# Eight-core attention and feed-forward kernel: every array in memory re-laid so that each load reads one contiguous piece per partition

### What does this kernel compute?

```python
x = x + xattn0(layernorm(x), ctx)   # 8 heads of 64, softmax, 4 windows of tokens with 16 keys each
x = x + ffn0(layernorm(x))          # 8 groups of tokens: (x @ W1.T + b1) @ W2.T + b2, no activation
x = x + xattn1(layernorm(x), ctx)   # 16 heads of 16, sigmoid in place of softmax
x = x + ffn1(x)                     # soft mixture: logits xn @ se.T over 1024 slots, dispatch softmax,
                                    # gelu(slots @ w1) @ w2, combine softmax
```

### What does the change do?

The host writes each array in the layout in which it lies on chip: 128 rows, one for each partition, each with all that the partition gets from one load. A load then has one contiguous piece per partition where it had two (`wk0`, `wv0`, `wkv1T`, `wqo1T`, `x`, `w1`, and `fw`), four (`wq0T`, `wo0`) or eight (`slot`, `w2`). So that one part of `fw` is one piece, a part's columns of both matrices now lie side by side in `w12r`, and `bias` and `fuse` address them there. Bytes, order of the loads, waits and arithmetic are the same.

```diff
--- before.py
+++ after.py
@@ -330,23 +330,17 @@
         @block.sync
         def _(sp):
             def load_w(g, k):
-                part = slice(2 * k * D, 2 * (k + 1) * D)
+                part = slice(k * 4 * D, (k + 1) * 4 * D)
                 if g >= 2:
                     sp.wait_ge(w_used, 4 * (g - 2) + k + 1)
                     sp.wait_ge(z_prod, 4 * (g - 2) + k + 1)
-                sp.dma_start(w12r[g % 2][:, :].rearrange("p (w n) -> p w n", w=2)[:, :, part], fw[g, :, :, part]).then_inc(in_w[g % 2][k], 16)
-
-            def ktiles(dst, src, n):
-                return dst[:, :].rearrange("p (k n) -> p k n", k=n), src.rearrange("(k p) n -> p k n", p=P)
-
-            xv = x.rearrange("(t p) d -> p t d", p=P)
-            xsv = xs[:, :].rearrange("p (t d) -> p t d", d=D)
+                sp.dma_start(w12r[g % 2][:, part], fw[g, k]).then_inc(in_w[g % 2][k], 16)
 
             def load_x(g):
-                sp.dma_start(xsv[:, 2 * g:2 * g + 2], xv[:, 2 * g:2 * g + 2]).then_inc(in_x[g], 16)
+                sp.dma_start(xg(g), x[g]).then_inc(in_x[g], 16)
 
             sp.dma_start(pack[:, :], packed).then_inc(in_pack, 16)
-            sp.dma_start(*ktiles(wq0s, wq0T, 4)).then_inc(in_q0, 16)
+            sp.dma_start(wq0s[:, :], wq0T).then_inc(in_q0, 16)
             load_x(0)
             load_w(0, 0)
             load_x(1)
@@ -357,11 +351,11 @@
             load_x(3)
             sp.wait_ge(consts, 3)
             sp.dma_start(z0[0:1, :], fb2).then_inc(in_b2, 16)
-            sp.dma_start(*ktiles(wkv1s, wkv1T, KT)).then_inc(in_kv1, 16)
+            sp.dma_start(wkv1s[:, :], wkv1T).then_inc(in_kv1, 16)
             for k in range(WPARTS):
                 load_w(1, k)
-            sp.dma_start(*ktiles(wqo_f, wqo1T, KT)).then_inc(in_qo, 16)
-            sp.dma_start(*ktiles(slot_s, slot, SM)).then_inc(in_slot, 16)
+            sp.dma_start(wqo_f[:, :], wqo1T).then_inc(in_qo, 16)
+            sp.dma_start(slot_s[:, :], slot).then_inc(in_slot, 16)
 
             def fuse(g, k):
                 if g + 2 < GROUPS:
@@ -397,9 +391,9 @@
             sp.wait_ge(se_lod, 4)
             sp.wait_ge(z_step, 4 * GROUPS)
             sp.wait_ge(b_out, GROUPS)
-            sp.dma_start(*ktiles(w2_f, w2, OC)).then_inc(in_ew2, 16)
+            sp.dma_start(w2_f[:, :], w2).then_inc(in_ew2, 16)
             sp.wait_ge(c_out, GROUPS)
-            sp.dma_start(*ktiles(w1_f, w1, KT)).then_inc(in_ew1, 16)
+            sp.dma_start(w1_f[:, :], w1).then_inc(in_ew1, 16)
 
             ov = out.rearrange("(t p) d -> t p d", p=P)
             for u in range(2):
@@ -419,13 +413,13 @@
 
             def bias(g, k):
 
-                w2g = w12r[g % 2][:, OC * D:]
+                w2k = w12r[g % 2][:, (4 * k + 2) * D:(4 * k + 4) * D]
                 pool.wait_ge(in_pack, 16)
                 pool.wait_ge(in_w[g % 2][k], 16 * (g // 2 + 1))
                 if k == 0 and g >= 1:
                     pool.wait_ge(z_step, 4 * g)
-                v3 = lambda t: t[:, 2 * k * D:2 * (k + 1) * D].rearrange("p (c n) -> p c n", c=2)
-                g_.tensor_tensor(v3(prod), v3(w2g), packs["b1"][:, g * OC + 2 * k:g * OC + 2 * k + 2].unsqueeze(2).to_broadcast([P, 2, D]),
+                pair_of = lambda t: t.rearrange("p (c n) -> p c n", c=2)
+                g_.tensor_tensor(pair_of(prod[:, 2 * k * D:2 * (k + 1) * D]), pair_of(w2k), packs["b1"][:, g * OC + 2 * k:g * OC + 2 * k + 2].unsqueeze(2).to_broadcast([P, 2, D]),
                                  ALU.mult).then_inc(z_prod, 1)
 
             def bias_sum(g, i):
@@ -507,8 +501,8 @@
         @block.scalar
         def _(act):
             a_ = nc.scalar
-            for dst, src, k, there in ((wk0s, wk0, KT, in_k0), (wv0s, wv0, KT, in_v0), (wo0s, wo0, 4, in_o0)):
-                act.dma_start(dst[:, :].rearrange("p (k n) -> p k n", k=k), src.rearrange("(k p) n -> p k n", p=P)).then_inc(there, 16)
+            for dst, src, there in ((wk0s, wk0, in_k0), (wv0s, wv0, in_v0), (wo0s, wo0, in_o0)):
+                act.dma_start(dst[:, :], src).then_inc(there, 16)
             act.dma_start(bo_s[:, :], bo.to_broadcast([P, D])).then_inc(in_bo, 16)
 
             def copy(dst, src, done):
@@ -1050,11 +1044,11 @@
                 pe_.wait_ge(in_w[g % 2][k], 16 * (g // 2 + 1))
                 if k == 0 and g >= 1:
                     pe_.wait_ge(c_lod, g)
-                w1g, w2g = w12r[g % 2][:, :OC * D], w12r[g % 2][:, OC * D:]
                 for c in (2 * k, 2 * k + 1):
+                    w1c, w2c = (4 * k + c % 2) * D, (4 * k + 2 + c % 2) * D
                     for m in range(KT):
-                        last = mm(bank[5][:, m * D:(m + 1) * D], w1g[:, c * D + m * P:c * D + (m + 1) * P],
-                                  w2g[:, c * D:(c + 1) * D], start=c == 0 and m == 0, stop=c == OC - 1 and m == KT - 1,
+                        last = mm(bank[5][:, m * D:(m + 1) * D], w12r[g % 2][:, w1c + m * P:w1c + (m + 1) * P],
+                                  w12r[g % 2][:, w2c:w2c + D], start=c == 0 and m == 0, stop=c == OC - 1 and m == KT - 1,
                                   skip_group_check=True)
                 last.then_inc(w_used, 1)
 
@@ -1283,13 +1277,14 @@
     mask_k = np.repeat((p[:, None] % PC // DH1 == np.arange(2)[None, :]), KEYS, axis=1).astype(np.float32)
     mask_v = (np.arange(PC)[None, :] // DH1 == p[:, None] // KEYS).astype(np.float32)
     shared = {
-        "wq0T": c(a["L0_xattn_Wq"].T), "wk0": a["L0_xattn_Wk"], "wv0": a["L0_xattn_Wv"], "wo0": a["L0_xattn_Wo"],
+        "wq0T": ktiles(a["L0_xattn_Wq"].T), "wk0": ktiles(a["L0_xattn_Wk"]), "wv0": ktiles(a["L0_xattn_Wv"]), "wo0": ktiles(a["L0_xattn_Wo"]),
         "bo": a["L0_xattn_bo"].reshape(1, D),
-        "wkv1T": np.concatenate([a["L1_xattn_Wk"].T, a["L1_xattn_Wv"].T], axis=1),
-        "wqo1T": np.concatenate([a["L1_xattn_Wq"].T, a["L1_xattn_Wo"].T], axis=1),
-        "slot": a["L1_ffn_slot_embeds"].reshape(SLOTS, D), "w1": a["L1_ffn_w1"], "w2": a["L1_ffn_w2"],
+        "wkv1T": ktiles(np.concatenate([a["L1_xattn_Wk"].T, a["L1_xattn_Wv"].T], axis=1)),
+        "wqo1T": ktiles(np.concatenate([a["L1_xattn_Wq"].T, a["L1_xattn_Wo"].T], axis=1)),
+        "slot": ktiles(a["L1_ffn_slot_embeds"].reshape(SLOTS, D)), "w1": ktiles(a["L1_ffn_w1"]), "w2": ktiles(a["L1_ffn_w2"]),
     }
-    fw = np.stack([a["L0_ffn_W1"].reshape(CORES, P, OC * D), a["L0_ffn_W2"].transpose(0, 2, 1).reshape(CORES, P, OC * D)], axis=2)
+    fw = np.stack([a["L0_ffn_W1"].reshape(CORES, P, WPARTS, 2 * D), a["L0_ffn_W2"].transpose(0, 2, 1).reshape(CORES, P, WPARTS, 2 * D)], axis=3)
+    fw = c(fw.reshape(CORES, P, WPARTS, 4 * D).transpose(0, 2, 1, 3))
     fb1 = a["L0_ffn_b1"].reshape(CORES, P, OC)
     fb2 = a["L0_ffn_b2"]
     positions = position_table()
@@ -1308,7 +1303,7 @@
         }
         arrays = dict(shared)
         arrays.update({
-            "x": c(np.roll(a["x"][b], -own * GT, axis=0)),
+            "x": c(np.roll(a["x"][b], -own * GT, axis=0).reshape(GROUPS, 2, P, D).transpose(0, 2, 1, 3).reshape(GROUPS, P, 2 * D)),
             "packed": np.concatenate([small[n] for n in PACK], axis=1),
             "fw": c(fw[groups]), "fb2": c(fb2[groups].reshape(1, -1)),
         })
```

### What does the profiler show before the change?

How to read it: one execution, slowest core, us unless ns; L and a number is a source line. 1 busy time by engine, 2 the same in 40 slices (tenths; PEclk the granted TensorE clock), 3 DMA queues, 4 the chain that set the end, 5 groups by cost and what they waited for, 6 DMA issues and landing times.

```text
span 240.2 us, 3927 instructions; the slowest of 8 cores (229.5 to 240.2 us)
## 1 busy us (share of the span) xinstructions
PE 212.2 (88%) x1536; PEld 194.7 (81%) x1536; DVE 141.1 (59%) x269; ACT 100.7 (42%) x177; POOL 83.3 (35%) x92
## 2 busy tenths in 40 slices
PE   8564996909877999999998999999999999999995
PEld 8453775808767999788868887999999999999995
DVE  0022398526996686977768345464788548284611
ACT  2000205064133335446753695977567172242300
POOL 2011479766858499844553200000001052000000
PEclk9755899995996799999999999999999999999999
DMA  5988899898440042305003100000000000000001
GB/s 119 265 185 232 185 242 280 201 255 239 103 119 4 1 104 62 96 3 176 3 0 111 68 0 3 0 0 3 0 0 4 0 3 0 0 3 0 4 0 44
DMA packets 13413, 18.71 MB, mean 78 GB/s; under 512 B 1105, under 2 KB 7889, under 8 KB 13394
## 3 DMA queue, kind: packets, MB, share of 16 engines
q1 hardware_dynamic: 12178, 16.75, 26.5%
q10 hardware_dynamic: 1216, 1.70, 2.8%
HBM read 16.23 MB, written 0.26 MB: 69 GB/s over the span
## 4 chain that ended last, share of the span: by engine, by line
PE 46%; DVE 17%; SPq 12%; ACT 9%; DMA 9%; issue 4%; POOL 2%; DVEq 0%; ACTq 0%
PE psum L291 13%; PE psum L293 12%; PE psum L292 12%; DMA slot_s<-in_slot 9%; SPq L337 6%; SPq L346 4%; ACT ef L612 4%; DVE e_lo L676 3%; DVE small L844 3%; PE psum L1056 3%; DVE top L879 2%; DVE lnB L710 2%; POOL small L451 2%; SPq L363 1%; PE psum L933 1%
## 5 line engine op out<-in xcount | busy, mean ns | idle before, releaser
L1056 PE MATMUL psum<-w12r 128*128 128x256 f32 x128 | 31.9, 398 | 4.4 <-DMA w12r<-in_fw 4.4
L1056 PEld LDWEIGHTS psum<-w12r 128*128 128x128 f32 x128 | 24.5, 200 | 8.1 <-DMA w12r<-in_fw 4.6
L485 POOL TENSOR_TENSOR w_lo<-w_f,w_hi 128x512 fp32r<-128x512 f32 x4 | 5.1, 1294 | 52.0 <-ACT w_hi L515 52.0
L428 POOL TENSOR_TENSOR prod<-w12r,pack 128x512 f32<-128x512 f32 x16 | 16.5, 1045 | 10.8 <-DMA w12r<-in_fw 10.1
L686 DVE BATCH_NORM_STATS2 small<-xs 128x6 f32<-128x256 f32 x32 | 11.9, 414 | 13.0 <-DMA xs<-in_x 12.8
L291 PE MATMUL psum<-e_lo,xn_hi 128*128 128x256 f32 x64 | 18.3, 287 | 0.0
L291 PE MATMUL psum<-w_lo,h_hi 128*128 128x256 f32 x64 | 18.3, 286 | 0.0
L291 PE MATMUL psum<-slT_lo,w_hi 128*128 128x256 f32 x64 | 18.3, 285 | 0.0
L293 PE MATMUL psum<-slT_hi,w_hi 128*128 128x256 f32 x64 | 18.1, 283 | 0.0
L292 PE MATMUL psum<-slT_hi,w_lo 128*128 128x256 f32 x64 | 18.1, 283 | 0.0
L293 PE MATMUL psum<-w_hi,h_hi 128*128 128x256 f32 x64 | 18.1, 283 | 0.0
(11 more groups left out here) (206 smaller groups left out, 655.5 us busy)
## 6 DMA issues: line engine op xcount, KB each, us to landing
w12r<-in_fw SPq DMA_DIRECT2D x16, 512.0 KB, 16.4
w_f<-in_w SPq DMA_DIRECT2D x2, 1024.0 KB, 5.3
xs<-in_x SPq DMA_DIRECT2D x4, 256.0 KB, 19.2
slot_s<-in_slot SPq DMA_DIRECT2D x1, 1024.0 KB, 20.5
q_stack<-q_hi SPq DMA_DIRECT2D x16, 64.0 KB, 2.0
wk0s<-in_wk ACTq DMA_DIRECT2D x1, 512.0 KB, 7.3
wq0s<-in_wq0T SPq DMA_DIRECT2D x1, 512.0 KB, 12.4
wv0s<-in_wv ACTq DMA_DIRECT2D x1, 512.0 KB, 12.1
```

What stands on the lines that cost most here:

```text
L428: g_.tensor_tensor(v3(prod), v3(w2g), packs["b1"][:, g * OC + 2 * k:g * OC + 2 * k + 2].unsqueeze(2).to_broadcast([P, 2, D]), ALU.mult).th ...
L1056: last = mm(bank[5][:, m * D:(m + 1) * D], w1g[:, c * D + m * P:c * D + (m + 1) * P], w2g[:, c * D:(c + 1) * D], start=c == 0 and m == 0, ...
```

### How fast was the old version?

| what | value |
|---|---|
| time, median of 3 runs | 240.16 us (237.97 to 241.01) |
| span of the profiled execution, slowest core (core 7) | 240.2 us |
| spans of the 8 cores | 229.5 to 240.2 us |
| mean granted TensorE clock, core 7 and core 6 | 0.936 and 0.963 |
| PE busy | 212.2 us (88%) |
| DVE, ACT, POOL busy | 141.1, 100.7, 83.3 us |
| mean DMA rate over the span | 78 GB/s |
| chain that ended last, by engine | PE 46%, DVE 17%, SyncE's queue 12%, ACT 9%, DMA 9% |
| largest DMA piece of that chain | `slot_s` from `in_slot`, from 30.93 us on, 20.52 us |

### What was expected?

The prediction took transfers to be the limit in the first 54 us, with TensorE waiting and close to full afterwards. It summed 240.2 - 4 - 1.5 + 0.5 = 235.2 us and predicted 235 us, 230 to 240 in 8 cases of 10.

### Faster or slower?

Change in run time: -2.8%.

The changed kernel takes 232.65 us (median of 4 runs, 231.73 to 233.93) where the kernel before takes 239.81 (4 runs, 237.97 to 241.01): 7.2 us less, a ratio of 0.972 with a 95% interval of 0.965 to 0.979.

The account below looks back on a forecast made before the run.

Parts of the forecast that it names:

- The time, 235 us in a range of 230 to 240, most likely faster by over 2%: Whole kernel: 235 us, 230 to 240 in 8 cases of 10; chance 0.52 for faster by over 2%.
- Transfers limit the first 54 us: First 54 us: DMA engines 84 to 94% busy from 36 to 54 us while TensorE waits.
- The rate rises because there are fewer and longer packets: SyncE's queue: 12178 packets take 84 ns each for a mean of 1.4 KB; pieces become 2 to 8 KB.
- two neighbouring stretches, 299 and 239 GB/s per busy share: Rates per busy share from 36 to 42 us and 42 to 48 us, read as time not being bytes alone.
- 260 to 280 GB/s, loads 5 us earlier: Loads landing by 51 us: 11 MB at 260 to 280 GB/s, against some 230, take about 42 us instead of 48.
- TensorE gets back 4 of the 6.26 us: Wait ahead of a probabilities transpose: about 4 us recovered, as ScalarE stood 7.55 us until `wqo_f` landed at 48.66 us.
- 1.5 of the 4.40 us: TensorE's wait for the first part of `w12r`: 1.5 of 4.40 us recovered.
- a later start is a later end: Between and behind the two waits TensorE is close to full, so delay there carries to the end.
- Half a microsecond goes to VectorE: Ahead of the same transposes VectorE has its own work, which takes back 0.5 us of the gain.
- The risk, that SyncE's faster issue crowds out ScalarE's early loads: `wv0` and `wo0` come later, TensorE runs more at half clock: about 243 us; chance 0.08 for slower.
- The rival, that the shared memory and not the packet sets the rate: Loads: shared memory sets the rate, so the time stays at 240 us; chance 0.40 for within 2%.

### Why was the prediction right in size and wrong in cause?

The measured cause: before the change, each load of the feed-forward weights `fw` read 2 KB out of every 8 KB of memory, at a pitch of exactly 8192 bytes, and that pitch slowed the loads and kept TensorE waiting in the first 60 us. With 256 unread bytes added to each row of `fw`, and nothing else touched, the kernel took 234.55 us against 239.25, ratio 0.980 (0.972 to 0.987); with `fw` stored densely but still read in two pieces of 2 KB per partition it took 232.78 us; the change itself took 232.65. With all the other arrays re-laid and `fw` left as it was, it took 240.62 us against 240.31: nothing.

- *The time, 235 us in a range of 230 to 240, most likely faster by over 2%.* It came out at 232.65 us, 7.2 us below 239.81 where 5 had been forecast. That the sum came so near is in part luck: it tied the faster loads to packets, which do not explain them, and put 4 of its 5 us on a wait whose removal alone gave nothing.
- *Transfers limit the first 54 us, and loads that land sooner let TensorE go on sooner.* Right. On core 7 TensorE's idle time in the first 60 us fell from 18.2 to 7.7 us, and its span from 240.2 to 228.8 us.
- *The rate rises because there are fewer and longer packets.* This is the step that failed. The changed kernel, with its pieces cut back to their old length and a 256-byte gap behind each, sent the old 13413 packets and still took 234.16 us (ratio 0.976 against 0.972), at 309 GB/s on core 7 from 20 to 40 us (before 246, changed kernel 333). The reasoning had read two neighbouring stretches, 299 and 239 GB/s per busy share, as the price of packets; it had not asked at which addresses each load reads. Longer pieces and fewer packets, without gaps, do raise the rate: from 20 to 40 us the eight cores read 304 to 314 GB/s in the kernel with gaps and 333 to 341 in the changed kernel. But the intervals of the two times overlap (0.966 to 0.986 and 0.965 to 0.979).
- *260 to 280 GB/s, loads 5 us earlier.* Too low. Over the first 40 us the eight cores read 279 to 310 GB/s (209 to 260 before), and the last of the early loads, `slot_s`, landed at 37.8 us on the latest core where it had landed at 51.8. The forecast's own figures gave more than 5 us: 11 MB at 260 to 280 GB/s take 39 to 42 us, which is 6 to 9 less than 48.
- *TensorE gets back 4 of the 6.26 us that it waited ahead of a transpose of attention probabilities, because ScalarE stood at `wqo_f`, and 1.5 of the 4.40 us that it waited for the first part of `fw`; a later start is a later end.* The waits shrank, the second by more than forecast: on core 7 to 1.86 and 0.58 us. But the 4 us were put on the wrong wait. With ScalarE's reads of `wqo_f` and `slot_s` moved behind the softmax steps and the loads as late as before, the wait of 6.26 us was gone and the kernel took 240.74 us against 240.31: on the mean of the cores TensorE idled 0.9 us less before 60 us, and 0.9 us more from 60 to 140 us, and what it lost less to the lower clock before 60 us it lost more behind. There a later start was no later end. The early wait is the one that goes with the time: the first product of `fw` started at up to 21.5 us before and at up to 17.8 us after, and the kernels whose latest core started it at 21.5 us or later (the one before, the one with ScalarE's reads moved, the one with all arrays but `fw` re-laid) took 240 us or so. That this wait alone decides is not shown, as no run moved it alone.
- *Half a microsecond goes to VectorE.* No run measured this term by itself. In the changed kernel TensorE still waited 1.1 to 2.0 us for VectorE ahead of the same transpose.
- *The risk, that SyncE's faster issue crowds out ScalarE's early loads.* It did not show: on core 7 TensorE's wait for `wv0` fell from 2.2 to 0.4 us, and `wo0` landed 12.6 us after its issue where it had taken 17.1.
- *The rival, that the shared memory and not the packet sets the rate, so that the time stays at 240.* It was nearer to the cause: the same packets at other addresses came faster. Its time was wrong, because the change moves the addresses too.

The Trainium skill, "DMA: Bandwidth & Descriptors", section "Latency and other measured facts", reports copies between arrays in memory that slow down where the rows of a tile lie at a large power of two (512 KiB: 207 GB/s, 4 MiB: 103), and that at 4 MiB a pad of 4 KiB gave the full rate (214) and one of 192 bytes did not; it calls its reason, memory channels that are hit in step, an inference. This case agrees in kind: 246 GB/s at a pitch of 8 KB and 317 at 8.25 KB on core 7. It differs in size, and here the measurement decides: the pitch that hurts is small, and a pad of 256 bytes was enough.

What stays open: why this pitch is slow was not shown, only that it is, and which of TensorE's early waits turns late loads into time. No run asked whether one core alone would see it, or which other pitches share it; a pitch of 2 KB, with `fw` stored densely in pieces of 2 KB, does not.

### What carries over to other kernels?

Before counting a load's packets, write down the addresses of its pieces: a slice of columns out of rows of 8 KB puts every piece at the same place in its row, and a pad on the host of a few hundred bytes per row is a one-line test. When loads limit a stretch, look for the first product that waits for one: here every kernel in which it stayed late, at 21.5 us or more, ended near 240 us, while a longer wait at 50 us, taken away, was given back later. (No run took away the early wait alone.) A change that makes eleven arrays tidy should be run with each suspect alone: one array carried most or all of this one (`fw` alone re-laid: ratio 0.976, all eleven: 0.972; the intervals overlap).

### What did the runs show of the hardware?

- The DMA share does not show this loss. On core 7 from 20 to 40 us the engines were 94% busy at 246 GB/s with the pitch of 8 KB, 98% at 317 GB/s with 8.25 KB, and 100% at 333 GB/s with dense pieces of 4 KB: a busy share near 1 does not say how fast the bytes come. That the engines wait for memory is a guess.
- Pieces of 2 KB, from 20 to 40 us on the eight cores: 233 to 281 GB/s with `fw` at a pitch of 8192 bytes, 290 to 322 at 8448, 278 to 315 at 10240, and 289 to 318 with the pieces one behind the other.
- The loss fell on the cores unevenly. Before, the cores read 233 to 281 GB/s from 20 to 40 us and their spans lay 10.7 us apart; after, 333 to 341 GB/s and 2.6 us.
